# The order of GpSimd's requests in the routed turns of an attention and mixture-of-experts layer

**Profiler page.** The page is one execution under the profiler, slowest core; times in us unless marked ns, Lnnn a source line. Parts: engine busy times, 40 slices in busy tenths (PEclk is TensorE's granted clock), DMA queues, the critical chain, the costliest instruction groups (busy, mean ns, idle before and its releaser), DMA issues.

```text
span 2554.2 us, 41900 instructions; the slowest of 8 cores (2518.4 to 2554.2 us)
## 1 busy us (share of the span) xinstructions
PE 2174.0 (85%) x14908; PEld 1407.2 (55%) x14908; DVE 898.7 (35%) x2261; ACT 788.8 (31%) x1092; POOL 814.8 (32%) x700
## 2 busy tenths in 40 slices
PE   3879998899999988888787787777787887889996
PEld 1434444554445566665555555555565555667774
DVE  4340466753245438712121121111121211224644
ACT  1313323322323232132232232222232322334652
POOL 1000000110001100025455554555555555562432
PEclk8989998999999998999899998899999989999998
DMA  9168987678869752157666667667656667523873
GB/s 200 41 82 94 100 149 177 183 139 103 105 96 208 215 193 95 54 183 152 149 142 129 134 144 154 131 139 150 141 102 141 103 137 144 81 44 121 282 265 126
DMA packets 163594, 352.91 MB, mean 138 GB/s; under 512 B 48538, under 2 KB 81322, under 8 KB 157248
## 3 DMA queue, kind: packets, MB, share of 16 engines
q0 software_dynamic: 117584, 215.14, 49.1%
q1 hardware_dynamic: 45808, 135.10, 15.6%
HBM read 493.15 MB, written 192.15 MB: 268 GB/s over the span
## 4 chain that ended last, share of the span: by engine, by line
PE 44%; DMA 27%; issue 12%; DVE 7%; POOL 6%; ACT 1%; another core or an unknown queue 0%; SPq 0%; POOLq 0%; DVEq 0%; ACTq 0%
DMA zd<-RA,XNB 13%; PE PS L831 12%; PE PS L853 9%; PE PS L685 9%; DMA RA<-wb,XNB 7%; PE PS L668 4%; PE PS L651 4%; DMA XS<-x 3%; POOL RT L559 3%; POOL RA L549 2%; PE PS L700 2%; DMA RG<-x 2%; PE PS L753 1%; PE PS L806 1%; DMA RA<-x 1%
## 5 line engine op out<-in xcount | busy, mean ns | idle before, releaser
L831 PE MATMUL PS<-XS,RA 128*128 128x256 bf16 x5056 | 594.5, 277 | 53.5 <-DMA RA<-wb,XNB 51.6
L831 PEld LDWEIGHTS PS<-XS,RA 128*128 128x128 bf16 x5056 | 495.5, 99 | 120.6 <-issue 58.4
L853 PE MATMUL PS<-RA 128*128 128x512 bf16 x1264 | 336.3, 423 | 168.3 <-DMA RA<-wb,XNB 143.2
L581 POOL DMA_INDIRECT zd<-RA,XNB x158 | 252.5, 1598 | 405.3 <-DMA zd<-RA,XNB 166.7
L1381 DVE TENSOR_SCALAR RA<-PS,RA 128x512 f32<-128x512 f32 x158 | 118.5, 751 | 730.5 <-PE PS L853 699.1
L853 PEld LDWEIGHTS PS<-RA 128*128 128x128 bf16 x1264 | 129.4, 106 | 353.3 <-issue 254.5
L1040 ACT COPY XS<-PS 128x1024 bf16<-128x1024 bf16 x190 | 192.1, 1011 | 400.6 <-PE PS L806 396.1
L549 POOL DMA_INDIRECT RA<-wb,XNB x237 | 241.9, 1021 | 139.5 <-PE PS L831 67.6
L1372 DVE TENSOR_TENSOR RA<-RA,PS 128x512 bf16<-128x512 f32 x222 | 152.3, 688 | 350.5 <-PE PS L831 347.3
L700 PE MATMUL PS<-RV,RA 128*128 128x512 bf16 x1024 | 239.2, 394 | 24.7 <-DVE RG L1179 24.7
L831 PE MATMUL PS<-XS,RX 128*128 128x256 bf16 x2048 | 236.7, 277 | 0.0
(11 more groups left out here) (189 smaller groups left out, 2010.1 us busy)
## 6 DMA issues: line engine op xcount, KB each, us to landing
wb<-w POOLq DMA_DIRECT2D x48, 1024.0 KB, 15.0
RG<-x SPq DMA_DIRECT2D x32, 512.0 KB, 8.0
x1d<-RG SPq DMA_DIRECT2D x32, 512.0 KB, 5.2
RV<-x1d SPq DMA_DIRECT2D x32, 512.0 KB, 8.5
RG<-zd SPq DMA_DIRECT2D x32, 512.0 KB, 7.8
out<-RV SPq DMA_DIRECT2D x32, 512.0 KB, 5.5
zd<-RG SPq DMA_DIRECT2D x20, 512.0 KB, 8.6
RA<-x SPq DMA_DIRECT2D x16, 512.0 KB, 8.7
```

Source lines behind the costliest of these rows:

```text
L581: g.indirect_dma_start(out=zd, out_offset=bass.IndirectOffsetOnAxis(ap=col(lidx, 2 * i + h), axis=0), in_=Y[m % 4], in_offset=None, bounds ...
L831: ins = t.matmul(bank((0 if first else 2) + j)[:, (gp % 2) * 256:(gp % 2 + 1) * 256], W[:, c0:c0 + P], XT[n % 2][:, a * 256:(a + 1) * 256] ...
L853: ins = t.matmul(bank(y_bank(n, q, dh)), ab[n % 2][:, a * 256 + q * P:a * 256 + (q + 1) * P], W[:, a * D + dh * 512:a * D + (dh + 1) * 512 ...
```

**Timings so far.**

| | us |
|---|---|
| median of 3 executions | 2549.84 |
| lowest | 2544.73 |
| the profiled execution: its time | 2555.71 |
| the profiled execution: span of its slowest core (core 0) | 2554.2 |
| spans of the 8 cores | 2518.4 to 2554.2 |
| PE busy over the span (85%) | 2174.0 |
| POOL busy over the span (32%) | 814.8 |

**Task.**

```python
def ffn(x, gate_w, w1, w2, w3, ws1, ws2, ws3):      # x: tokens x 1024
    scores = softmax(x @ gate_w.T)                  # 16 experts in 4 groups
    # the best 2 groups, and in them the best 4 experts of each token
    c = zeros((T, 16)).at[arange(T)[:, None], indices].add(weights)
    h1 = einsum('td,edi->tei', x, w1)               # i: 512
    h3 = einsum('td,edi->tei', x, w3)
    y = einsum('tei,eid,te->td', silu(h1) * h3, w2, c)
    z = (silu(x @ ws1) * (x @ ws3)) @ ws2           # shared expert, 1024 wide
    return y + z
```

**Change tried.** In each turn, GpSimd makes the same requests in another order. Before: first weights of turn i+1, accumulation of half 0, second weights of turn i, rows, third weights of turn i+1, accumulation of half 1. After: second weights of turn i, accumulations of halves 0 and 1, third weights of turn i+1, rows, first weights of turn i+2. Each request keeps its own wait on TensorE. Of the accumulations, half 0 waits for both of the turn before, as it did, and half 1 no longer waits for another one by itself: that of two places back is the half 1 for which half 0 waited.

```diff
--- before.py
+++ after.py
@@ -571,13 +571,11 @@
                 g.wait_ge(s_y, 4 * NA + 2 * i + h + 1)
                 g.wait_ge(v_y, 2 * i + h + 1)
                 j = 2 * i + h
-                if j >= 2:
-                    for r in (2, 1) if h == 0 else (2,):
-                        g.wait_ge(d_add[(j - r) % 4], 16 * ((j - r) // 4 + 1))
-                elif j == 1:
-                    pass
-                else:
+                if j == 0:
                     front_stored(g)
+                elif h == 0:
+                    g.wait_ge(d_add[(j - 2) % 4], 16 * ((j - 2) // 4 + 1))
+                    g.wait_ge(d_add[(j - 1) % 4], 16 * ((j - 1) // 4 + 1))
                 g.indirect_dma_start(out=zd, out_offset=bass.IndirectOffsetOnAxis(ap=col(lidx, 2 * i + h), axis=0),
                                      in_=Y[m % 4], in_offset=None, bounds_check=last_x, oob_is_err=False,
                                      compute_op=ALU.add).then_inc(d_add[j % 4], 16)
@@ -588,22 +586,23 @@
             load_w(W3, wb3, 0, d_w3)
             load_w(W2, wb2, 0, d_w2)
             gather_x(NA + 2)
+            g.wait_ge(t_h1, 2 * (H0[NA] + 1))
+            load_w(W1, wb1, 1, d_w1)
             for i in range(RT):
                 n = NA + i
-                if i + 1 < RT:
-                    g.wait_ge(t_h1, 2 * (H0[n] + 1))
-                    load_w(W1, wb1, i + 1, d_w1)
                 if i >= 1:
-                    add_y(i - 1, 0)
                     g.wait_ge(t_y, 4 * n)
                     load_w(W2, wb2, i, d_w2)
-                if i + 3 < RT:
-                    gather_x(n + 3)
+                    add_y(i - 1, 0)
+                    add_y(i - 1, 1)
                 if i + 1 < RT:
                     g.wait_ge(t_h3, 2 * (H0[n] + 1))
                     load_w(W3, wb3, i + 1, d_w3)
-                if i >= 1:
-                    add_y(i - 1, 1)
+                if i + 3 < RT:
+                    gather_x(n + 3)
+                if i + 2 < RT:
+                    g.wait_ge(t_h1, 2 * (H0[n + 1] + 1))
+                    load_w(W1, wb1, i + 2, d_w1)
             add_y(RT - 1, 0)
             add_y(RT - 1, 1)
 
```

**After the run.** New time over old: 0.9285, so faster.

| | before | after |
|---|---|---|
| median, us | 2549.84 when the prediction was made | 2370.02 (4 executions) |
| lowest, us | 2544.73 | 2352.13 |
| ratio to before, 95% interval | | 0.9285 [0.9194, 0.9377] |
| bytes moved by DMA, MB | 352.91 | 352.90 |
| core 4: span, us | 2548.4 | 2350.6 |

The ratio says 7.15%, or 182 us of 2550. Ratios compare only executions in which no group of cores was slowed by a lower clock; the profiled execution of the changed kernel had slowed cores, so both kernels are read on core 4, which kept 0.970. Before, core 4 is like core 0 of the earlier trace rows, with 173.1 us where core 0 has 143.2.

What follows compares the result with a forecast made beforehand. The prediction took PE's waits for weights in the routed stage, mainly second weights before the down projection, as the cost to cut. Terms: -115 spared waits, +30 new waits, +10 lower clock = -75 us, or 2475 us; range 2400 to 2545.

Steps and rivals of the forecast that it cites:

- That the second weights would come in time: Routed turns: second weights, requested right after a down projection, land in time, sparing about 115 of 143 us of waits.
- 195 us of waits for weights against 208 us of idle time: Routed stage: of PE's 208 us idle, 195 end when a load of weights lands, 143.2 of them before the down projection.
- How the wait came about: Before the second weights stood half 0's accumulation and, ahead of it, GpSimd's wait for the other to land, 166.7 us.
- New waits of the third weights behind the pair: Both accumulations now precede the third weights, rows and next first weights: 30 us of new waits over 79 turns.
- 10 us for a lower clock on a fuller PE: Whole kernel: a busier PE is granted a lower clock than the 0.92 before, costing 10 us.
- The way to the other side: Third weights land 16 us after the down projection, each turn grows 1 us: 2630 us; slower by over 2%: chance 0.08.

**Why the forecast had the right direction and too small a size.**

**What was measured.** The time fell by 7.15% (ratio 0.9285 [0.9194, 0.9377]), to 2370 us; the forecast was 2475 us, with a range that began at 2400, so the time came out below it. The gain of 182 us is two and a half times the 75 of the forecast.

**The main cause.** In the kernel before, the second weights were asked for on average 4.7 us after their buffer had come free, because GpSimd first waited for the landing of the last turn's half-1 accumulation and then put another accumulation ahead of them. The down projection waited 173 us for them on core 4. After the change the request comes 0.9 us after the buffer is free with no accumulation of that turn ahead, and this wait is nil. With only the second weights put back behind the accumulations, in the otherwise changed kernel, the gain went: 2533.84 and 2549.83 us against 2548.9 of before, with about 1% left in the average of the cores.

**That the second weights would come in time: right, and larger than forecast.** The forecast was that the second weights, asked for right after a down projection, would spare it 115 of the 143 us that it waited for them on core 0. All of it went; on core 4 it was 173 us, some 10 to 20 of them work without a record (an estimate). I had counted on a remainder that nothing in the profile asked for. Moving the second weights alone, with the rest of the old order kept, already brought this wait to 2.5 us. The forecast also set 195 us of waits for weights against 208 us of idle time, but had counted the first over 1150 us and the second over 1050; over the same 1050 us the waits are 185.8 us. The sum does not rest on it.

**How the wait came about: the forecast named both causes, and they do not weigh alike.** With the old order kept and only the wait for the other half's landing taken away (the half-1 accumulations went to another table), the ratio was 0.9345 [0.9254, 0.9435] and the down projection waited 48 us. So of its 173 us, some 125 went with the wait of GpSimd, and some 48 stayed with the one accumulation ahead in the queue. That kernel leaves half 1 out of the sum that is read later, and whether the second table helped by itself is not shown. But taking the wait away by pairing the accumulations ahead of the second weights gave only 0.9831 [0.9753, 0.9909]: the wait for a landing was exchanged for a second accumulation in front, and for GpSimd's waits until ScalarE and VectorE had the results ready (213.9 and 134.2 us).

**New waits of the third weights behind the pair, charged at 30 us: the place was right, the size failed.** The waits ahead of the product with the third weights rose from 27.0 us to 34.0, so 7 us and not 30, and those ahead of the one with the first weights fell from 30.0 to 23.3; together they are 57 us before and after. The forecast had the third weights land about 13 us after the down projection, just where they are needed. In the turn whose down projection ended at 1538.1 us they were asked for at 1544.01 and landed 6.10 us later, 12.0 us after it, and the product waited 0.44 us. The small size was not safe, though: with the rows asked for ahead of the third weights and all else as changed, the waits of the hidden products were 115.4 us (111.8 of them for the third weights) and the ratio 0.9507 [0.9447, 0.9566]. What was left out of the sum is that the change also shifts the third weights ahead of the rows, and that this pays for the place behind the pair.

**10 us for a lower clock on a fuller PE: the step that failed worst, for it had the wrong sign.** The granted clock of the routed stage rose from 0.92 to 0.99. During a wait of 9.31 us for weights the clock fell to 0.50, and the down projection after it took 5.55 us where an undisturbed one takes 3.40. On core 4 the down projections averaged 270 ns of busy time per product before (320.0 us for 1185) and 229 after (289.6 us for 1264), or 52 us over 1264. Many waits were thus paid twice, once as idle time and once in the products behind them; of the 51 waits ahead of a down projection, 28 were followed by a slower one (4.4 to 5.9 us, where 3.2 is full speed for the same records) and 23 were not. The chain of waits of the kernel before could have told it: there 8 products of a late down projection took 3.59 us, while 32 hidden products, each half as wide, took 3.51; after the change 16 products of a down projection, from 1534.52 to 1537.97 us, take 3.45 us. The Trainium skill, in "TensorE: Matmul & The Clock Gate", Part 1, has it that "the default state is throttled, and activity releases the throttle". By that a PE with fewer gaps keeps the higher level; the trace agrees, with 0.99 after against 0.92 before; by it too, my 10 us had the wrong sign.

**The sum again, with measured terms, on core 4.** About 135 us less idle time and 62 us less busy time make the 197 us by which the routed stage shrank. The split is good to some 20 us, since the trace before lacks 58 matmul records. Against the forecast's terms: 115 us of spared waits measured as 173 in the profile, or some 155 to 160 without the missing records (an estimate); 30 us of new waits for weights, as none in all; 10 us lost to the clock, as 62 gained. The 16.4 us that the down projection now waits for ScalarE were in no term. It is not known how much of the 62 us would have come with a smaller cut of the waits.

**The way to the other side, 8 us for each accumulation and a turn longer by 1 us: did not happen.** The routed stage went from 1189 to 993 us on core 4, or from 15.1 to 12.6 us for each of the 79 turns. Even with the pair put ahead of the second weights, in the otherwise changed kernel, it was 1151 us, or 14.6 us a turn.

**What stays open.** With half 1's accumulation left last in the turn, the hidden products waited 120.5 us, of which 113.9 were for the first weights, the request that then stands behind it. With the second weights moved alone, the waits were 94.8 us, shared by the third weights (49.9) and the first (44.9). The place in the queue fits both, but no run moved the first weights by themselves, and the first of the two rests on one execution. That half 1's accumulations into another table also relieve the memory in some way besides taking the wait away was not excluded.

**What to carry to other kernels.**

When one engine makes all requests of a loop, list for each request when its buffer comes free, when its data is needed, and what the issuer waits for and queues in between; ask first for what has the least slack, and put stores and accumulations, which only free buffers, behind it. A wait of the issuer costs every request after it, so look at its idle time even where its busy share is low (32% here). And price a wait of TensorE at more than its length: here 135 us less idle time came with 62 us of faster products.

**What the runs showed of the hardware.**

- A load whose indices all lie outside the table still takes time to land. At most 16 of the 79 turns bring a new expert, so at most 48 of the 237 loads move bytes, and yet the median from request to landing was 4.9 us on core 4 before. With the pair ahead of the second weights the down projection waited for them 72 times, 2.5 us each (180.6 us in all).
- That such a load comes late behind accumulations does not show that their data has landed by then. The Trainium skill says, in "DMA: Bandwidth & Descriptors", section "Two DMAs through the same engine are not ordered", that descriptors of one queue start in order but that only the completion semaphore tells that a write has landed. No run here shows a write overtaken; the run without the wait wrote its halves to separate tables for that reason.
- The clock level fell in a wait of 9.31 us: 0.86 and then 0.50 in the stretches without products, 0.50 in the one in which they began again. The down projection that began at 0.50, and ended near 1.00, took 5.55 us, 1.6 times the 3.40 of a full-clock one. After a wait of 3.70 us the clock was still 1.00.
- With all 8 cores computing, the routed stage of the changed kernel ran at a granted clock of 0.99 on core 4, and of 40 stretches of 4 us from 1300 us on, 37 had 1.00. The three below it, at 0.57, 0.80 and 0.77, stand at or right after gaps of PE.
